# Cross attention and a block-quantised FFN on one core: a new order for the first two batches

## The chip, the cores and the metric

The kernel runs on one core of a Trainium2 chip. The metric is device time in microseconds (us) of one execution. The engines are TensorE (PE in the rows; PEld is its weight load), VectorE (DVE), ScalarE (ACT), GpSimd (POOL) and SyncE (SP, which only issues transfers). Each works through its own instructions in program order and waits at semaphores for the others.

## What is computed

`x` and `ctx` are 8 batches of 128 channels by 256 positions. A layer norm along the positions, a cross attention with 16 heads of 8 channels, a residual, a second layer norm, and an FFN whose inputs and weights are rounded to block formats of 32 elements.

```python
q = einsum('oc,bct->bot', Wq, layernorm(x)) + bq     # k and v likewise, from ctx
dot = einsum('bhdt,bhds->bhts', q, k) / sqrt(8)
mask = target_mask[..., None] * source_mask[..., None, :]
dot = mask * dot - (1 - mask) * 1e6
amap = softmax(dot, axis=-1) * mask
x = x + einsum('bhts,bhds->bhdt', amap, v)
h = layernorm(x)
x = x + mx_linear(silu(mx_linear(h, w_gate)) * mx_linear(h, w_up), w_down)
```

## The kernel before

Queries and keys are made for pairs of batches (four pairs, `p` 0 to 3; `i` is 0 for keys and 1 for queries). `project(p)` on TensorE makes both; `masked_projection` on VectorE adds the bias and masks them into `qk_f`. To multiply float32 values with bfloat16 matmuls, each is split into three parts: `high_part` (ScalarE, a cast), `remainder` (a subtraction), `mid_part` (ScalarE, a cast of the remainder), `low_part` (a subtraction). For pairs 0 and 1 VectorE makes remainders and low parts, for pairs 2 and 3 GpSimd does. `spread` copies the parts by transfers into `qs` and `ks`, where the six products of parts of a head lie on six partitions; rows that carry the mask (`fill`) come through DRAM: VectorE makes them, ScalarE copies four of them, `fill_write` stores them, `fill_rows` reads them back.

The attention runs in steps `k` of 8 units `n` (1 unit: two heads' groups of one batch). Step `k` computes the first scores of batch `k` (`qk1` on TensorE, `max_group` on VectorE, the negative row maxima) and, two steps later (`LAG` 2), the second scores of batch `k - 2` (`qk2`), their exponentials on ScalarE (`probs`) and the products with the values (`values`). Between them lies the shift by the row maximum: `shift_transpose(k-1)` on TensorE at unit 2 of step `k`, `copy_shift(.., 0)` on ScalarE, `shift_remainder` on VectorE at unit 3, `copy_shift(.., 1)` on ScalarE, `shift_lowest` on GpSimd, and three transfers (`shift_rows`) on SyncE into `qs`. `qk2(0, 0)` waits for the last of them; on TensorE it stands ahead of batch 2's first scores.

The values of a pair are four tiles of `project_v(p, n)`, all in the PSUM bank `o_bank[0]`, the first with the bias, which a transfer of GpSimd (`bv_k`) brings. `masked_values(p)` on ScalarE copies them out; the next pair's tiles wait for these copies. Before, one tile stands in each of the units 0 to 15, behind the unit's `qk1`, and the projections of pairs 2 and 3 stand whole in units 7 and 11. VectorE makes the statistics (`statistics`, `moments`) and the normalised rows, GpSimd the reciprocal root (`rstd_of`). Behind the last `rstd_of` GpSimd issues eight small transfers of the mask (`tm_c`), then the parts of pairs 2 and 3, then `shift_lowest(0)`. Meanwhile the FFN's weights are loaded and quantised by VectorE and GpSimd in the free room of steps 1 to 9; the FFN follows from 169 us on.

The order is written out by hand: each engine's block is a list of calls and loops. The lines that set it here are these:

```python
PROJ_UNIT = {7: 2, UNITS + 3: 3}                     # TensorE and VectorE, L218
if 0 <= n - SHIFT_UNIT < 2 and 0 <= k - 1 < B:       # ScalarE, L785
    copy_shift(k - 1, n - SHIFT_UNIT)
```

## Time and profile before

| | before |
|---|---|
| time, median of 2 runs | 233.01 us (231.68 and 234.35) |
| time of the profiled execution | 230.85 us |
| its span, first to last instruction | 229.0 us |
| VectorE busy | 192.0 us, 84% |
| TensorE busy (mean granted clock 0.903) | 162.5 us, 71% |
| GpSimd busy | 148.9 us, 65% |
| ScalarE busy | 127.6 us, 56% |
| moved by transfers | 20.27 MB |

Busy shares are means over the whole span. The chain that ended last is followed back from the last instruction, at each step to what released it; waits are listed by the engine that waited and by what ended the wait.

### The profile page before, as it was taken

The numbers are of one execution on the slowest core, as the hardware profiler recorded it, in microseconds if no ns is written. First come the engines' busy times: TensorE is split into PE (matmuls) and PEld (weight loads), VectorE is DVE, ScalarE is ACT, GpSimd is POOL, SyncE is SP. The second block draws the span as 40 slices with busy tenths as digits, with TensorE's granted clock in tenths as the row PEclk, the third lists the DMA queues.
The fourth block names the chain that finished last, engine by engine and source line by source line (L and its number), as shares of the span: only waits on it lengthen the run. The fifth ranks groups of instructions, "written<-read, shape, count | busy, mean of one in ns | idle before, by whom it ended". The sixth has DMA issues, their size and how long they took to land.

```text
span 229.0 us, 4093 instructions
## 1 busy us (share of the span) xinstructions
PE 162.5 (71%) x1368; PEld 69.1 (30%) x1368; DVE 192.0 (84%) x346; ACT 127.6 (56%) x250; POOL 148.9 (65%) x183
## 2 busy tenths in 40 slices
PE   1644689964989786985998769773983677587374
PEld 0211334431333322431334222221131134345262
DVE  7577699895999999899898999978648998899840
ACT  3433011574688694694697866974774326525432
POOL 4155018764287769887874549899825579698840
PEclk9999999975899999798599997997699779979979
DMA  5679999933637612111111011201212000000002
GB/s 160 176 191 278 306 216 202 285 121 86 191 80 205 214 29 50 31 32 26 32 37 44 27 30 29 50 10 31 52 50 52 27 0 23 24 1 23 23 23 72
DMA packets 21876, 20.27 MB, mean 89 GB/s; under 512 B 4744, under 2 KB 20512, under 8 KB 21856
## 3 DMA queue, kind: packets, MB, share of 16 engines
q1 hardware_dynamic: 20224, 18.49, 31.5%
q0 software_dynamic: 624, 0.93, 1.5%
q10 hardware_dynamic: 1008, 0.60, 1.3%
q8 instruction: 11, 0.18, 0.4%
q14 instruction: 9, 0.07, 0.1%
HBM read 10.96 MB, written 2.56 MB: 59 GB/s over the span
## 4 chain that ended last, share of the span: by engine, by line
PE 25%; DVE 18%; issue 16%; POOL 15%; DMA 9%; ACT 8%; SPq 5%; ACTq 1%; POOLq 0%
DVE negmax L910 9%; PE o_bank L1256 7%; POOL qk_p L570 5%; ACT probs L774 5%; PE s_bank L1230 5%; SPq L295 4%; PE r_bank L1208 3%; PE o_bank L1179 3%; POOL cs L560 2%; DMA sg<-sg 2%; DMA den_c<-att_d 2%; DMA fill_d<-wf 2%; DMA att_d<-o_sb 2%; PE o_bank L1332 2%; PE o_bank L1279 1%
## 5 line engine op out<-in xcount | busy, mean ns | idle before, releaser
L910 DVE TENSOR_REDUCE negmax<-r_bank 128x4 f32<-128x1024 f32 x64 | 77.4, 1213 | 5.6 <-PE r_bank L1208 5.5
L774 ACT ACTIVATE probs<-s_bank 128x512 f32<-128x512 f32 x112 | 61.4, 598 | 19.1 <-PE s_bank L1230 18.3
L1230 PE MATMUL s_bank<-qs,ks 64*128 64x256 bf16 x224 | 41.1, 298 | 15.6 <-ACT probs L774 11.6
L1256 PE MATMUL o_bank<-probs,v_s 128*9 128x256 f32 x512 | 43.8, 417 | 6.4 <-ACT probs L774 4.0
L1208 PE MATMUL r_bank<-ks,qs 64*128 64x256 bf16 x256 | 38.1, 309 | 3.5 <-DMA qs<-qk_p 2.1
L1304 PE MATMUL r_bank<-qk_f,x_qt 128*128 128x512 bf16 x64 | 19.3, 447 | 12.9 <-DVE xn L1024 11.6
L1230 PEld LDWEIGHTS s_bank<-qs,ks 64*128 64x128 bf16 x224 | 14.5, 99 | 41.2 <-ACT probs L774 31.6
L501 POOL TENSOR_TENSOR qk_r<-wf,w_am 128x512 f32<-128x512 f32 x12 | 13.3, 1110 | 11.4 <-DVE w_am L957 11.4
L1208 PEld LDWEIGHTS r_bank<-ks,qs 64*128 64x128 bf16 x256 | 15.5, 100 | 11.6 <-issue 5.0
L728 ACT ACTIVATE sg<-r_bank 128x512 f32<-128x512 f32 x16 | 9.6, 597 | 16.6 <-PE r_bank L1304 16.6
L507 POOL TENSOR_TENSOR qk_r<-qk_r 128x512 f32<-128x512 f32 x12 | 15.3, 1276 | 4.3 <-DVE qk_r L1017 4.3
L560 POOL TENSOR_TENSOR cs<-xn,probs 128x512 f32<-128x512 f32 (+1 forms) x8 | 13.4, 1670 | 6.6 <-DVE probs L957 6.6
L509 POOL TENSOR_TENSOR qk_r<-qk_r 128x512 f32<-128x512 f32 x12 | 15.4, 1287 | 0.9
L570 POOL TENSOR_TENSOR qk_p<-probs 128x1024 bf16<-128x1024 fp8e4 (+1 forms) x8 | 15.5, 1938 | 0.6 <-DVE probs L1033 0.6
L1256 PEld LDWEIGHTS o_bank<-probs,v_s 128*9 128x9 f32 x512 | 7.8, 89 | 24.8 <-ACT probs L774 14.0
L512 POOL TENSOR_TENSOR wf<-qk_r,w_am 128x512 bf16<-128x512 f32 x12 | 13.9, 1160 | 0.9
L636 ACT ACTIVATE v_s<-o_bank,sm_col 128x128 f32<-128x128 f32 x16 | 4.6, 369 | 16.3 <-PE o_bank L1179 16.3
L1304 PEld LDWEIGHTS r_bank<-qk_f,x_qt 128*128 128x128 bf16 x64 | 6.1, 106 | 22.6 <-issue 17.3
L735 ACT ACTIVATE qk_p<-s_bank 128x1024 bf16<-128x1024 bf16 x8 | 8.2, 1024 | 6.9 <-PE s_bank L1317 6.7
L1033 DVE TENSOR_SCALAR probs<-cs 128x1024 fp8e4<-128x1024 f32 x8 | 11.0, 1375 | 1.0 <-POOL cs L560 1.0
L1024 DVE TENSOR_TENSOR xn<-sg,r_bank 128x512 f32<-128x512 f32 x16 | 10.5, 679 | 1.0 <-ACT sg L728 1.0
L436 POOL TENSOR_SCALAR var_e<-mv 128x2 f32<-128x2 f32 x4 | 0.8, 192 | 16.0 <-DVE mv L847 15.9
(122 smaller groups left out, 324.6 us busy)
## 6 DMA issues: line engine op xcount, KB each, us to landing
ks<-qk_p SPq DMA_DIRECT2D x23, 128.0 KB, 2.8
qs<-qk_p SPq DMA_DIRECT2D x23, 128.0 KB, 2.6
att_d<-o_sb SPq DMA_DIRECT2D x32, 36.0 KB
xs<-in_x SPq DMA_DIRECT2D x4, 256.0 KB, 4.3
cs<-in_ctx SPq DMA_DIRECT2D x4, 256.0 KB, 4.4
wf<-in_L_ffn_w_gate SPq DMA_DIRECT2D x1, 1024.0 KB, 14.0
wf<-in_L_ffn_w_up SPq DMA_DIRECT2D x1, 1024.0 KB, 17.0
wf<-in_L_ffn_w_down SPq DMA_DIRECT2D x1, 1024.0 KB, 5.5
```

Source lines behind the costliest of these rows:

```text
L501: gp.tensor_tensor(blocks(w_y[:, c % 2, :]), blocks(wf[:, c, :]), per_block(w_am[:, c, 1, :]), ALU.mult).then_inc(wy_done, 1)
L507: gp.tensor_tensor(w_y[:, c % 2, :], w_y[:, c % 2, :], w_m[:, c % 2, :], ALU.add).then_inc(pool_w, 1)
L509: gp.tensor_tensor(w_y[:, c % 2, :], w_y[:, c % 2, :], w_m[:, c % 2, :], ALU.subtract).then_inc(pool_w, 1)
L512: gp.tensor_tensor(blocks(w_q(c)), blocks(w_y[:, c % 2, :]), per_block(w_am[:, c, 2, :]), ALU.mult).then_inc(wq_done, 1)
L560: gp.tensor_tensor(blocks(y_s[:, b % 2, 0:n]), blocks(inter[:, b % 2, 0:n]), per_block(i_am[:, b, 1, 0:n // MXB]), ALU.mult).then_inc(ys_d ...
L570: gp.tensor_tensor(blocks(i_q[:, b % 2, 0:n]), blocks(i_q8[:, b % 2, 0:n]), per_block(i_am[:, b, 2, 0:n // MXB]), ALU.mult).then_inc(iq_do ...
L774: act.activation(probs[:, u % PR, :, :], s_room(b, n, e).rearrange("p (i t) -> p i t", t=T), ACT.Exp, scale=1.0 / SQRT_HD).then_inc(exp_do ...
L910: ve.tensor_reduce(negmax[:, b % 2, th, :, 2 * g:2 * g + 2], r_bank[m % 2][:, :, :].rearrange("p e (i s) -> p e i s", s=S), op=ALU.max, ax ...
L1208: last = pe.matmul(r_bank[m % 2][:, e, S * i2:S * (i2 + 1)], qs[rows, 2 * h4 + i2, cols_of(b, 128, 128 * th)], ks[rows, 2 * h4 + i2, cols_ ...
L1230: last = pe.matmul(s_room(b, n, e)[:, T * i2:T * (i2 + 1)], ks[rows, 2 * h4 + i2, cols_of(b, 128, 128 * sh)], qs[rows, 2 * h4 + i2, cols_o ...
L1256: last = pe.matmul(o_bank[g // 2][32 * j:32 * j + HD + 1, T * (g % 2):T * (g % 2 + 1)], v_s[:, TH * b + sh, H2 * e + 2 * g + i2, :], probs ...
L1304: last = pe.matmul(r_bank[hf][:, i, :], x_qt[:, th, b * C:(b + 1) * C], w[:, th, 512 * hf:512 * hf + 512], start=(th == 0), stop=(th == TH ...
```

## The change

It lays out the first two steps anew, and two things in all steps. On TensorE the values of pair 0 stand ahead of `project_q(1)` and so ahead of all scores; those of pairs 1 to 3 follow in units 0 to 11. `project` is split into a call for the keys (units 1 and 4 for pairs 2 and 3) and one for the queries (units 3 and 6), all in step 0. VectorE follows with its masked projections, statistics and normalised rows. GpSimd takes the four copies of the fill rows from ScalarE and the remainders and low parts of pair 1 from VectorE; its split of the value bias stands ahead of the transfers of the fill rows. For all of pairs 1 to 3 remainder and low part now alternate for each `i`. SyncE loads pair 3 behind the spreads of pair 1. ScalarE's `copy_shift(.., 1)` moves from unit 3 to unit 4 of each step.

GpSimd from the last two reciprocal roots to the lowest part of batch 0's shift; `var_e`, `rstd`: statistics, `tm_c`: mask, `qk_r`: remainder, `qk_p`: low part, `shift_h`: shift. Before:

```order
L436 TENSOR_SCALAR var_e<-mv 128x2 [waits mv_done]
L438 TENSOR_TENSOR rstd<-var_e,mhalf 128x2 [waits pool]
L486 DMA tm_c<-in_mask_Bx1x_fk 128x1x32 x8
L442 TENSOR_TENSOR qk_r<-qk_f,qk_p 128x512 [waits hi_done] x2
L447 TENSOR_TENSOR qk_p<-qk_r,qk_p 128x512 [waits mid_done] x2
L442 TENSOR_TENSOR qk_r<-qk_f,qk_p 128x512 [waits hi_done] x2
L447 TENSOR_TENSOR qk_p<-qk_r,qk_p 128x512 [waits mid_done] x2
L578 TENSOR_TENSOR shift_h<-shift_r,shift_h 16x256 [waits shift_part]
```

The same place now, from pair 1's last low part to pair 2's two keys and queries; pair 3's four rows like these and the shift follow:

```order
L447 TENSOR_TENSOR qk_p<-qk_r,qk_p 128x512 [waits mid_done]
L436 TENSOR_SCALAR var_e<-mv 128x2 [waits mv_done]
L438 TENSOR_TENSOR rstd<-var_e,mhalf 128x2 [waits pool]
L436 TENSOR_SCALAR var_e<-mv 128x2 [waits mv_done]
L438 TENSOR_TENSOR rstd<-var_e,mhalf 128x2 [waits pool]
L495 DMA tm_c<-in_mask_Bx1x_fk 128x1x32 x8
L442 TENSOR_TENSOR qk_r<-qk_f,qk_p 128x512 [waits hi_done]
L447 TENSOR_TENSOR qk_p<-qk_r,qk_p 128x512 [waits mid_done]
L442 TENSOR_TENSOR qk_r<-qk_f,qk_p 128x512 [waits hi_done]
L447 TENSOR_TENSOR qk_p<-qk_r,qk_p 128x512 [waits mid_done]
```

Pair 1's parts moved ahead of the roots, and each low part now stands ahead of the next remainder.

ScalarE from pair 2's high parts to pair 3's values (`v_s`: copies of values; `shift_h`: the shift). Before:

```order
L622 ACTIVATE qk_p<-qk_f 128x512 [waits k_rd0,kf_done]
L622 ACTIVATE qk_p<-qk_f 128x512 [waits q_rd0,qf_done]
L629 ACTIVATE qk_p<-qk_r 128x512 [waits r_done] x2
L703 ACTIVATE shift_h<-o_bank 16x256 [waits shift_tr]
L636 ACTIVATE v_s<-o_bank,sm_col 128x16x8 [waits smc_done,v_ones,v_proj]
L636 ACTIVATE v_s<-o_bank,sm_col 128x16x8 x3
L703 ACTIVATE shift_h<-shift_r 16x256 [waits shift_rest]
L622 ACTIVATE qk_p<-qk_f 128x512 [waits k_rd1,kf_done]
L622 ACTIVATE qk_p<-qk_f 128x512 [waits q_rd1,qf_done]
L629 ACTIVATE qk_p<-qk_r 128x512 [waits r_done] x2
```

Now:

```order
L628 ACTIVATE qk_p<-qk_f 128x512 [waits k_rd0,kf_done]
L635 ACTIVATE qk_p<-qk_r 128x512 [waits r_done]
L628 ACTIVATE qk_p<-qk_f 128x512 [waits q_rd0,qf_done]
L635 ACTIVATE qk_p<-qk_r 128x512 [waits r_done]
L642 ACTIVATE v_s<-o_bank,sm_col 128x16x8 [waits smc_done,v_ones,v_proj]
L642 ACTIVATE v_s<-o_bank,sm_col 128x16x8 x3
L702 ACTIVATE shift_h<-o_bank 16x256 [waits shift_tr]
L702 ACTIVATE shift_h<-shift_r 16x256 [waits shift_rest]
L628 ACTIVATE qk_p<-qk_f 128x512 [waits k_rd1,kf_done]
L635 ACTIVATE qk_p<-qk_r 128x512 [waits r_done]
L628 ACTIVATE qk_p<-qk_f 128x512 [waits q_rd1,qf_done]
L635 ACTIVATE qk_p<-qk_r 128x512 [waits r_done]
```

High and middle parts alternate, and the first copy of the shift stands behind the copies of pair 2's values; pair 3's parts stand behind the second copy, as before.

TensorE at the head of step 0, as a piece of the difference (`s_bank`: projections, `o_bank`: values, `r_bank`: scores):

```order
-L1165 MATMUL s_bank<-xn,w_t 128x512 [waits qf_done,xn_done]
-L1208 MATMUL r_bank<-ks,qs 128x256 [waits fill_rd,smc_done,q_rd0,k_rd0]
-L1208 MATMUL r_bank<-ks,qs 128x256 x3
-L1176 MATMUL o_bank<-sg 128x512 [waits bv_rows,ones_set,wt_copied]
-L1179 MATMUL o_bank<-w_t,cs 128x128
-L1208 MATMUL r_bank<-ks,qs 128x256 x4
...
+L1180 MATMUL o_bank<-sg 128x512 [waits bv_rows,ones_set,wt_copied]
+L1183 MATMUL o_bank<-w_t,cs 128x128 x4
+L1169 MATMUL s_bank<-xn,w_t 128x512 [waits qf_done,xn_done]
+L1216 MATMUL r_bank<-ks,qs 128x256 [waits fill_rd,smc_done,q_rd0,k_rd0]
```

Pair 0's four tiles and their bias moved from between the scores to ahead of the queries of pair 1.

The diff, cut to these parts:

```diff
-        PROJ_UNIT = {7: 2, UNITS + 3: 3}
...
-                        elif p == 1:
-                            sp.wait_ge(lo0_done, 3 + i)
                         else:
-                            sp.wait_ge(lo_done, 2 * (p - 2) + i + 1)
+                            sp.wait_ge(lo_done, 2 * (p - 1) + i + 1)
...
-            for p in range(2, PAIRS):
-                load_c(p)
-                load_x(p)
-                load_mask(p)
+            load_c(2)
+            load_x(2)
+            load_mask(2)
             spread_pair(1)
+            load_c(3)
+            load_x(3)
+            load_mask(3)
+            sp.wait_ge(fill_wr, 64)
...
+            gp.wait_ge(fill_high, 1)
+            gp.tensor_copy(fill2[:, 0, 0:3:2, :], fill2[:, 0, 1:2, :].to_broadcast([B, 2, T])).then_inc(fills, 1)
+            gp.tensor_copy(fill2[:, 1, 3:6:2, :], fill2[:, 1, 1:2, :].to_broadcast([B, 2, T])).then_inc(fills, 1)
+            gp.wait_ge(fill_mid, 1)
+            gp.tensor_copy(fill2[:, 0, 3, :], fill2[:, 0, 4, :]).then_inc(fills, 1)
+            gp.tensor_copy(fill2[:, 1, 2, :], fill2[:, 1, 4, :]).then_inc(fills, 1)
...
+            for i in range(2):
+                remainder(1, i, 3 + i)
+                low_part(1, i, 3 + i)
             rstd_of(4, 6, 5)
             rstd_of(6, B, 6)
...
                 for i in range(2):
                     remainder(p, i, 2 * p + i + 1)
-                for i in range(2):
                     low_part(p, i, 2 * p + i + 1)
...
-            for i in range(2):
-                high_part(1, i, (kf_done, qf_done)[i])
-                mid_part(1, i)
+            high_part(1, 0, kf_done)
+            mid_part(1, 0)
             masked_values(0)
+            high_part(1, 1, qf_done)
+            mid_part(1, 1)
             masked_values(1)
...
+            for p in range(2, PAIRS):
+                for i in range(2):
+                    high_part(p, i, (kf_done, qf_done)[i])
+                    mid_part(p, i)
+                if p == 2:
+                    masked_values(2)
+                    copy_shift(0, 0)
+                    copy_shift(0, 1)
             masked_values(3)
...
-                    if 0 <= n - SHIFT_UNIT < 2 and 0 <= k - 1 < B:
-                        copy_shift(k - 1, n - SHIFT_UNIT)
+                    if n in (SHIFT_UNIT, SHIFT_UNIT + 2) and 0 <= k - 1 < B:
+                        copy_shift(k - 1, (n - SHIFT_UNIT) // 2)
...
+                    if k == 0 and n in (0, 3):
+                        q = 2 + n // 3
+                        ve.wait_ge(ld_x[q], 16)
+                        statistics(2 * q)
+                        statistics(2 * q + 1)
+                        moments(2 * q, 2 * q + 2)
+                    if k == 0 and n in (2, 5):
+                        q = 2 + n // 5
+                        ve.wait_ge(rstd_done, q + 1)
+                        normalised(2 * q)
+                        normalised(2 * q + 1)
+                    if k == 0 and n in (1, 4):
+                        p = 2 + n // 4
                         masked_projection(p, 0, s_bank[0], k_proj, kf_done)
+                    if k == 0 and n in (3, 6):
+                        p = 2 + n // 6
                         masked_projection(p, 1, s_bank[1], q_proj, qf_done)
...
-            project(1)
+            project_k(1)
+            for n in range(V_TILES):
+                project_v(0, n)
+            project_q(1)
...
+                    if k == 0 and n in (1, 4):
+                        project_k(2 + n // 4)
+                    if k == 0 and n in (3, 6):
+                        project_q(2 + n // 6)
+                    if UNITS * k + n < V_TILES * (PAIRS - 1):
+                        project_v((UNITS * k + n) // V_TILES + 1, (UNITS * k + n) % V_TILES)
```

## Rows read from the trace of the kernel before

**Rows 1.** Busy time by stretch; us, then each engine's busy us (instructions), granted clock, transfers.
```profile
24.07:53.54 29.47, 22.94 (x106) 10.87 (x106) 26.79 (x38) 9.85 (x26) 16.25 (x22) 0.92 0.88 206
...
54.80:107.00 52.20, 42.94 (x480) 16.69 (x480) 49.71 (x91) 37.70 (x73) 36.89 (x36) 0.93 0.38 103
```

**Rows 2.** Waits from 54.8 to 168: who waited for whom, us, times, longest.
```profile
ACT shift_h L703 <- DVE shift_r L919: 11.3, 6, 2.9
...
DVE negmax L910 <- PE r_bank L1208: 2.9, 4, 2.3
```

**Rows 3.** The start, from the chain and the timeline: start, us, what [idle before].
```profile
9.23 4.22 DMA fill_d<-wf
...
20.00 4.94 DMA sg<-sg
...
25.66 0.72 PE o_bank L1179 x2
26.38 0.54 PE r_bank L1208 x4
...
3.73 0.41 DVE L831 CAST wf<-num 8x512 bf16<-8x512 f32 x1
...
5.72 0.63 ACT L652 ACTIVATE wf<-wf 8x512 bf16<-8x512 bf16 x1
...
10.44 0.63 ACT L622 ACTIVATE qk_p<-qk_f 128x512 bf16<-128x512 f32 x1 [2.97 <-issue]
...
26.96 2.49 DVE L910 TENSOR_REDUCE negmax<-r_bank 128x4 f32<-128x1024 f32 x2 [1.67 <-PE r_bank L1208]
```

**Rows 4.** The chain that ended last, from pair 3's high part to the second scores.
```profile
47.12 0.62 ACT qk_p L622
47.81 2.27 POOL qk_r L442 x2
...
52.96 1.80 DMA qs<-shift_h
54.80 0.61 PE s_bank L1230 x2
```

**Rows 5.** Groups: GpSimd 5 to 54, VectorE 24 to 47; count, busy us, mean ns, idle before.
```profile
L442 POOL TENSOR_TENSOR qk_r<-qk_f,qk_p 128x512 f32<-128x512 f32 x4 | 4.5, 1153 | 3.3 <-ACT qk_p L622 3.3
...
L486 POOL DMA_DIRECT2D tm_c<-in_mask_Bx1x_fk x8 | 4.3, 556 | 0.0
...
L910 DVE TENSOR_REDUCE negmax<-r_bank 128x4 f32<-128x1024 f32 x13 | 15.6, 1214 | 2.6 <-PE r_bank L1208 2.5
L860 DVE SCALAR_TENSOR_TENSOR qk_f<-s_bank,bias,tm_b 128x512 f32<-128x512 f32 x4 | 2.9, 743 | 0.1
L864 DVE TENSOR_SCALAR xn<-xs,mv,rstd 128x256 f32<-128x256 f32 x4 | 1.5, 422 | 0.0
L842 DVE BATCH_NORM_STATS2 stats<-xs 128x6 f32<-128x256 f32 x4 | 1.5, 413 | 0.0
L875 DVE TENSOR_TENSOR qk_p<-qk_r,qk_p 128x512 bf16<-128x512 f32 x1 | 0.7, 693 | 0.7 <-ACT qk_p L629 0.7
```

**Rows 6.** Transfers by line: count, KB each, median us from issue to landing.
```profile
xs<-in_x SPq DMA_DIRECT2D x4, 256.0 KB, 4.3
```

**Rows 7.** The timeline where GpSimd, ScalarE and TensorE take turns: start, us, what [idle before].
```profile
35.08 0.69 POOL L438 TENSOR_TENSOR rstd<-var_e,mhalf 128x2 f32<-128x2 f32 x1
...
41.02 2.27 POOL L442 TENSOR_TENSOR qk_r<-qk_f,qk_p 128x512 f32<-128x512 f32 x2 [1.02 <-ACT qk_p L622]
...
45.49 1.14 ACT L636 ACTIVATE v_s<-o_bank,sm_col 128x128 f32<-128x128 f32 x4 [1.28 <-PE o_bank L1179]
...
46.69 0.38 PE L1176 MATMUL o_bank<-sg 3*128 3x512 bf16 x1 [0.91 <-ACT v_s L636]
```

**Rows 8.** The timeline: the projection of keys of pairs 2 and 3, two matmuls each.
```profile
35.75 2.08 PE L1159 MATMUL s_bank<-cs,w_t 128*128 128x512 f32 x2
...
43.25 1.12 PE L1159 MATMUL s_bank<-cs,w_t 128*128 128x512 f32 x2
```

More of the change, by code:

```diff
@@ L478, in _ @@
             gp.dma_start(bv_k[:, :], bv_p[:, :, :]).then_inc(bv_rows, 16)
+            gp.wait_ge(fill_wr, 64)
+            for i in range(2):
+                fill_rows(gp, i, slice(0, PC), fill_rd)
+            rstd_of(2, 4, 3)
+            gp.memset(v_s[:, :, :, HD:HD + 1], 1.0).then_inc(v_ones, 1)
             gp.memset(ident_b[:, :], 0.0).then_inc(pool, 1)
@@ L885, in _ @@
                 statistics(b)
+            moments(2, 4)
+            masked_projection(0, 1, s_bank[1], q_proj, qf_done)
             low_part(0, 0)
-            masked_projection(0, 1, s_bank[1], q_proj, qf_done)
-            moments(2, 4)
             remainder(0, 1)
@@ L894, in _ @@
                 normalised(b)
-            remainder(1, 0)
-            low_part(1, 0)
             masked_projection(1, 1, s_bank[1], q_proj, qf_done)
             ve.memset(o_bank[1][:, :], 0.0).then_inc(o_zero, 1)
-            remainder(1, 1)
-            low_part(1, 1)
             def max_group(b, n):
@@ L1101, in _ @@
                         max_group(k, n)
-                    if k == 0 and n in (2, 4):
-                        ve.wait_ge(ld_x[1 + n // 2], 16)
-                        statistics(2 + n)
-                        statistics(3 + n)
-                    if k == 0 and n in (3, 5):
-                        moments(1 + n, 3 + n)
-                    if k == 0 and n in (6, 7):
-                        ve.wait_ge(rstd_done, n - 3)
-                        normalised(2 * n - 8)
-                        normalised(2 * n - 7)
-                    if UNITS * k + n in PROJ_UNIT:
-                        p = PROJ_UNIT[UNITS * k + n]
+                    if k == 0 and n in (0, 3):
[11 more added lines that the diff above has]
+                        p = 2 + n // 4
                         masked_projection(p, 0, s_bank[0], k_proj, kf_done)
+                    if k == 0 and n in (3, 6):
+                        p = 2 + n // 6
                         masked_projection(p, 1, s_bank[1], q_proj, qf_done)
@@ L1159, in project, with project_q @@
                 pe.matmul(s_bank[0][:, :], w_t[:, 0, :], cs[:, cols], start=True, stop=True).then_inc(k_proj, 1)
+            def project_q(p):
+                cols = slice(PC * p, PC * (p + 1))
                 if p == 0:
@@ L1182, in project_v @@
                     last.then_inc(v_proj, 1)
-            project(0)
+            project_k(0)
+            project_q(0)
             transpose_w(2)
```

56 lines of the change are left out of this document (16 added, 40 removed).

## The prediction

> **What bounds the kernel now.** I read the busy time by stretch first, then the waits, the chain that ended last, and the timeline of the first 56 us; times in the text are us from the start of the profiled span. The change touches almost only what runs before batch 0 meets its second scores (`qk2(0, 0)`), at 54.80 [rows 4]. From there on VectorE is the bound: it is busy 49.7 of the 52.2 us up to 107 [rows 1]. In that later stretch it waits for scores only 2.9 us in all, 2.3 of them at one place, its start [rows 2]. So the question is when `qk2(0, 0)` can begin: by what that moment moves, all that follows moves.
>
> Before it the rows show four losses. ScalarE copies the mask's fill rows from 5.72 on, so the last fill write, issued at 9.23, lands at 13.45, and the first high part of keys runs only at 10.44 [rows 3]. The value bias lands at 24.94, and VectorE's second maximum waits 1.67 us for it, because the value tiles stand between two groups of scores on TensorE [rows 3]. From the first maximum (24.07) to 53.54 VectorE is busy 26.8 of 29.5 us, so it is nearly the bound there too [rows 1]. Then comes the chain to 54.80: high parts of pair 3 on ScalarE, two remainders and two low parts on GpSimd, the lowest shift part, its transfer: 7.7 us from 47.12 [rows 4].
>
> **The change part by part.**
> *Fill copies to GpSimd.* No row shows an 8x512 copy there. The nearest one-input row is ScalarE's 0.63 [rows 3]; a two-input 128x512 on GpSimd is 1.15 [rows 5]. So two large copies and two of half the size cost between 1.9 and 3.5 us; I take 2.3, since a copy reads half of what the two-input row reads. The first rows are marked at 4.14 [rows 3], so the copies end at 6.5 (6.0 to 7.7), where ScalarE's end at about 7.5: writes and the keys' high part come 1.0 sooner. At the upper end nothing is gained.
>
> *Bias of the values.* Its split now stands ahead of the fill transfers on GpSimd, which no longer hold it up; it can be issued at about 10.7 and by its 4.94 us lands near 15.6 [rows 3]. Pair 0's values then run on TensorE before any score, 0.6 and four tiles of 0.72 [rows 3], and `project_q(1)` behind them, 2.1 [rows 8], ends near 21. The 1.67 us wait is gone. The spreads of pair 0 go out 1.0 sooner, so scores can start near 21.6 and the first maximum near 22.2 instead of 24.07: -1.9.
>
> *Pair 1's parts to GpSimd.* VectorE loses four operations of 0.69, two of which stood right ahead of its first maximum; on GpSimd each costs 1.15 [rows 5]. So 2.8 us leave VectorE and 4.6 come to GpSimd, and it is GpSimd that matters: the reciprocal root of batches 4 and 5 is queued behind them, and SyncE holds the loads of pair 3 until pair 1's last low part. From `project_q(1)` at 21: masked 0.74, high 0.62, remainder 1.15, middle 0.62, low 1.15 [rows 4, 5] give 25.3; SyncE sends one spread and the context load (some 0.6 each), so x of pair 3 goes out at 26.4 and lands after 4.3, at 30.7 [rows 6]. By the Trainium skill (GPSIMD Engine Reference, section 4.1 Engine selection) two-input elementwise work belongs on VectorE, GpSimd taking about twice as long. The trace agrees in sign: 1.15 against 0.69 is 1.67 times; at twice, this chain would end 0.5 later and the sum would be 235.8.
>
> *Projections spread over units 1, 3, 4 and 6 of step 0.* VectorE's work is the same in total. Its path to the moments of batches 6 and 7 is four maxima, four statistics and their moments, one masked projection, two normalisations: 4 x 1.2 + 4 x 0.41 + 0.74 + 2 x 0.42 [rows 5], 8.0 us, so 30.2; the load at 30.7 is later and decides. With 1.0 for statistics and moments and 1.0 on GpSimd the reciprocal root is done at T = 32.7. Before, T was 35.77 [rows 7]. So far 3.1 us are won.
>
> *What stands behind T.* Here the order takes back more. GpSimd first issues eight transfers of the mask, 4.3 us [rows 5], then pair 2's parts, now in turn with ScalarE instead of two by two. Before, those 4.3 us were hidden: GpSimd waited another 1.02 us for ScalarE behind them [rows 7]. ScalarE's copies of pair 2's values stand behind pair 2's second middle part, and TensorE's values of pair 3 wait for these copies ahead of unit 1's scores of batch 1. So: 4.3, remainder 1.15, middle 0.7, low 1.15, remainder 1.15, middle 0.7 and value copies 1.14 [rows 5, 7] make T + 10.3. TensorE stood 0.91 us in such a wait before [rows 7]; now VectorE, done with batch 0 at about 40, idles with it until 43.
>
> Then 1.1 for bias, one tile and scores, three maxima 3.6, the shift's remainder 0.4 and its copy 0.5 make T + 15.9. Pair 3's parts are still queued behind that copy on ScalarE and ahead of `shift_lowest(0)` on GpSimd. GpSimd now waits for each middle part, 0.75 twice, so the chain of 7.7 becomes 9.2 [rows 4]. Hence `qk2(0, 0)` at T + 25.1 = 57.8, where it was T + 19.0.
>
> *TensorE's level.* Two matmuls of the first projection took 2.08 at 35.75 and 1.12 at 43.25 [rows 8], the 1.2 and the 2.4 GHz level; the granted column over the whole stretch is 0.92 [rows 1]. Before the long rows at 54.80 (0.61 for two) TensorE had idled [rows 4]; idling behind the value copies I expect it at the lower level in batch 1 too. Bias, tiles, scores and shift transposes on the way then cost about 1.7 more: 59.5. If it is there throughout step 0, TensorE alone needs 8 x 0.54 + 4 x 2.08 + 8 x 0.72 = 18.4 us and the biases for it [rows 3, 8], and the moment is about 60. I take 59.2: **+4.4** against 54.80.
>
> *The shift's copy at unit 4 instead of 3, in each step.* ScalarE waited 11.3 us for the shift remainder in six steps [rows 2]; now two exponentials fill that time. VectorE hardly waits for their scores, so little of it comes back; where the wait was short, the copy and the denominators behind it on SyncE come up to 0.4 later. I take +0.1, with -0.7 and +0.9 as ends.
>
> **Sum.** 230.85 (the profiled execution, span 229.0) + 4.4 + 0.1 = 235.3. The two runs shown lie above it (median 233.01), so I forecast 236.0.
>
> **The rivals.**
> *Forecast, 0.50:* the moment lies at 58.2 to 60.2; 234 to 237.
>
> *A, the loads come early and TensorE is at its upper level, 0.28.* Values and projection now follow each other on TensorE, 5.6 us without a gap, before the first score. If x of pair 3 lands by 29.5, T is 31 and the moment 56.2, at best 55.5: 231.6 to 234, say 232.8. For it: the slow rows ended in the midst of projections [rows 8]. Against: once it is fast, step 0 leaves TensorE waiting. By the Trainium skill (TensorE: Matmul & The Clock Gate, section Why this matters for your kernels) matmuls without gaps keep the clock up and idle gaps drop it; the wait behind the value copies would drop it again.
>
> *B, faster by over 2%, 0.05:* ScalarE's 11.3 us count after all. Then exponentials must hold up VectorE's scores in every step, against its 2.9 us of such waits [rows 2]. All of it would be 224; the limit, 226.2, is passed from 9.1 on.
>
> *C, slower still, 0.17:* the fill copies cost 3.5, the bias and x of pair 3 each land 1 us later, and TensorE is at the lower level throughout: the moment is 61.5 to 63, 237.6 to 239.
>
> **From cases to numbers.** About 2% is what a measurement of this kernel can tell from no change. The limit for slower is 235.5 against 230.85; half of the forecast case and all of C lie beyond: 0.42. Faster is B, 0.05; within 2% is 0.53. The range runs from A's best to C's end with half a us for the higher runs, 231.5 to 239.5; the forecast's own is 234 to 238.
>
> **What would show it.** First maximum near 22.2 and no wait behind it; x of pair 3 landing after VectorE asks for it; eight mask transfers on GpSimd right behind the reciprocal root, then TensorE idle for some 3 us for the value copies and VectorE with it; `qk2(0, 0)` at 58 to 60, 9.2 behind pair 3's first high part; after that the steps as long as before. I am wrong if that moment lies below 55, or if the steps behind it get shorter by over 1 us in all.

## The result and the profile after

| | before | after |
|---|---|---|
| time, median | 232.59 us (26 runs) | 235.63 us (27 runs) |
| ratio to before, 95% interval | 1 | 1.0094 (1.0064 to 1.0124) |
| profiled execution, its own time | 230.85 us | 232.81 us |
| its span, mean granted clock of TensorE | 229.0 us, 0.903 | 230.9 us, 0.882 |
| VectorE / GpSimd busy | 192.0 / 148.9 us | 190.2 / 155.3 us |
| second scores of batch 0 begin | 54.80 us [rows 4] | 60.23 us |

The change makes the kernel 0.9% slower, about 2.2 us: within 2%, though the interval leaves one out. (The ratio is taken over undisturbed executions alone, and below a moment is given only where the profiled execution was one of them; the medians, over all executions, lie further apart.) The profile does not move as one piece: the second scores of batch 0 start 5.4 us later, while the span grows by 1.9 only.

The start, from the timelines of the kernel after by engine (start, us, what, [idle before <- who ended it]); it answers to [rows 3]:

```profile
4.21 1.12 POOL L462 COPY wf<-wf 8x512 bf16<-8x512 bf16 x1 [0.37 <-DVE wf L828]
5.29 0.78 POOL L463 COPY wf<-wf 8x512 bf16<-8x512 bf16 x1
...
6.57 0.58 POOL L466 COPY wf<-wf 8x256 bf16<-8x256 bf16 x1
...
7.23 0.32 ACTq L617 DMA_DIRECT2D fill_d<-wf  x1
...
10.17 0.63 ACT L628 ACTIVATE qk_p<-qk_f 128x512 bf16<-128x512 f32 x1 [3.75 <-issue]
...
10.89 0.59 POOL L479 DMA_DIRECT2D sg<-sg  x1 [0.29 <-POOL sg L476]
...
14.48 0.60 PE L1180 MATMUL o_bank<-sg 3*128 3x512 bf16 x1
...
21.60 0.61 PE L1216 MATMUL r_bank<-ks,qs 64*128 64x256 bf16 x4 [2.42 <-DMA qs<-qk_p]
...
22.25 1.23 DVE L907 TENSOR_REDUCE negmax<-r_bank 128x4 f32<-128x1024 f32 x1 [1.68 <-PE r_bank L1216]
```

The copies now end at 7.15, the first fill write goes out at 7.23 (7.55 before), the values' bias is used at 14.48 (25.08 before), and VectorE's first maximum starts at 22.25 (24.07 before).

While GpSimd copies, VectorE makes the other fill rows, and takes longer for them. Two of its three operations, before and then after:

```profile
4.90 0.41 DVE L835 CAST wf<-den 8x512 bf16<-8x512 f32 x1
5.35 0.41 DVE L837 TENSOR_TENSOR wf<-den,wf 8x256 bf16<-8x256 f32 x1
```

```profile
4.90 0.71 DVE L832 CAST wf<-den 8x512 bf16<-8x512 f32 x1
5.64 0.71 DVE L843 TENSOR_TENSOR wf<-den,wf 8x256 bf16<-8x256 f32 x1
```

From pair 1's spreads to the second scores, from the same timelines; it answers to [rows 4, 7]:

```profile
23.88 3.84 SPq L294 DMA_DIRECT2D qs<-qk_p  x6
...
28.41 0.50 SPq L316 DMA_DIRECT2D xs<-in_x  x1
...
31.97 0.75 DVE L835 BATCH_NORM_STATS2 stats<-xs 128x6 f32<-128x256 f32 x2 [1.99 <-DMA xs<-in_x]
...
33.37 0.70 POOL L438 TENSOR_TENSOR rstd<-var_e,mhalf 128x2 f32<-128x2 f32 x1
34.01 4.26 POOL L495 DMA_DIRECT2D tm_c<-in_mask_Bx1x_fk  x8
38.29 1.17 POOL L442 TENSOR_TENSOR qk_r<-qk_f,qk_p 128x512 f32<-128x512 f32 x1
...
44.21 0.60 PE L1180 MATMUL o_bank<-sg 3*128 3x512 bf16 x1 [1.69 <-ACT v_s L642]
...
46.12 2.49 DVE L907 TENSOR_REDUCE negmax<-r_bank 128x4 f32<-128x1024 f32 x2 [2.34 <-PE r_bank L1216]
...
50.65 0.41 ACT L702 ACTIVATE shift_h<-shift_r 16x256 bf16<-16x256 f32 x1 [1.75 <-DVE shift_r L916]
50.98 0.61 ACT L628 ACTIVATE qk_p<-qk_f 128x512 bf16<-128x512 f32 x1
...
57.70 0.66 POOL L584 TENSOR_TENSOR shift_h<-shift_r,shift_h 16x256 bf16<-16x256 f32 x1
...
60.23 0.60 PE L1238 MATMUL s_bank<-qs,ks 64*128 64x256 bf16 x2 [6.10 <-DMA qs<-shift_h]
```

SyncE issues pair 1's twelve spreads in one row from 20.04 to 27.72, and x of pair 3 behind them. VectorE waits for this x. The last reciprocal root, called the root from here on, ends at 34.07. The eight mask transfers, pair 2's parts, the value copies, the shift copy and pair 3's parts then follow one another to 60.23. VectorE's longest wait stands at the end of this chain:

```profile
61.31 1.22 DVE L907 TENSOR_REDUCE negmax<-r_bank 128x4 f32<-128x1024 f32 x1 [5.34 <-PE r_bank L1216]
```

Busy time by stretch of the kernel after; it answers to [rows 1] (us, busy us of PE, PEld, DVE, ACT, POOL with counts, granted clock, transfers):

```profile
22.25:60.23 37.98, 22.31 (x97) 9.48 (x97) 26.05 (x37) 9.21 (x23) 18.16 (x24) 0.63 0.73 169
```

VectorE's work here is much as it was (26.8 us in [rows 1]), but spread over 38 us. TensorE's granted clock over this stretch is 0.63. The 0.92 of [rows 1] is no fair measure against it: in that stretch the four matmuls of a group of scores took 0.61 us, as at the lower level, from 22.67 to 35.22 although the column says 1.00 there. The plain difference lies in batch 1's scores, which ran at the upper level before (first line) and run at the lower one now (second):

```profile
41.21 0.39 PE L1208 MATMUL r_bank<-ks,qs 64*128 64x256 bf16 x4
```

```profile
45.47 0.61 PE L1216 MATMUL r_bank<-ks,qs 64*128 64x256 bf16 x4
```

Behind that moment, to the last shift remainder, the steps are shorter. The same view of the kernel before, then of the kernel after:

```profile
54.80:148.15 93.35, 76.91 (x860) 29.44 (x862) 88.38 (x166) 70.09 (x138) 65.67 (x75) 0.91 0.28 72
```

```profile
60.23:151.36 91.13, 76.57 (x862) 28.90 (x862) 88.09 (x167) 71.74 (x138) 65.67 (x75) 0.98 0.28 74
```

The stretch is 2.2 us shorter, with the clock granted at 0.98 instead of 0.91, and another 1.3 in the tail behind it (80.85 and 79.54 us). The waits behind the moment (who <- whom: us, times, longest), two more of the kernel before and then three of the kernel after that answer to [rows 2]:

```profile
PEld s_bank L1230 <- ACT probs L774: 31.6, 48, 2.6
...
DVE den_c L929 <- DMA den_c<-att_d: 3.2, 5, 1.0
```

```profile
PEld s_bank L1238 <- ACT probs L771: 15.9, 34, 0.8
...
ACT shift_h L702 <- DVE shift_r L916: 3.1, 4, 1.1
...
DVE den_c L926 <- DMA den_c<-att_d: 2.0, 4, 1.0
```

ScalarE's waits for the shift remainder fell from 11.3 us to 3.1, TensorE's for ScalarE's exponentials by half, and VectorE's for the denominators (`den_c`) from 3.2 to 2.0.

### The profile page after: what moved, and what is told of

Its sections match the earlier page's. It is cut to its first block, busy times and chain, and to the rows that moved or that the text cites. A ratio compares the mean times of both kernels' runs of the same rounds, so it can differ in the third digit from the quotient of the medians.

```text
span 230.9 us, 4094 instructions
## 1 busy us (share of the span) xinstructions
PE 162.4 (70%) x1368; PEld 67.6 (29%) x1368; DVE 190.2 (82%) x342; ACT 127.3 (55%) x246; POOL 155.3 (67%) x191
## 4 chain that ended last, share of the span: by engine, by line
DVE 33%; POOL 17%; issue 17%; PE 9%; SPq 8%; ACT 6%; DMA 6%; ACTq 1%; POOLq 1%
DVE negmax L907 14%; SPq L294 6%; POOL qk_p L576 4%; DMA den_c<-att_d 4%; PE o_bank L1264 3%; ACT probs L771 3%; DVE xn L1021 2%; POOL qk_r L442 2%; POOL tm_c L495 2%; DVE w_am L939 2%; DMA tm_b<-in_mask_Bx1x_fk 2%; DVE probs L1030 2%; POOL qk_p L447 1%; POOL shift_h L584 1%; DVE w_am L946 1%
## 5 line engine op out<-in xcount | busy, mean ns | idle before, releaser
L907 DVE TENSOR_REDUCE negmax<-r_bank 128x4 f32<-128x1024 f32 x64 | 77.4, 1211 | 10.3 <-PE r_bank L1216 10.2
L771 ACT ACTIVATE probs<-s_bank 128x512 f32<-128x512 f32 x112 | 62.6, 593 | 22.3 <-PE s_bank L1238 21.3
L1238 PE MATMUL s_bank<-qs,ks 64*128 64x256 bf16 x224 | 39.7, 285 | 7.8 <-DMA qs<-shift_h 6.1
L1264 PE MATMUL o_bank<-probs,v_s 128*9 128x256 f32 x512 | 41.3, 396 | 5.2 <-ACT probs L771 3.3
L1216 PE MATMUL r_bank<-ks,qs 64*128 64x256 bf16 x256 | 31.8, 303 | 14.1 <-DVE negmax L907 11.2
L1312 PE MATMUL r_bank<-qk_f,x_qt 128*128 128x512 bf16 x64 | 19.8, 456 | 12.0 <-DVE xn L1021 11.3
L1238 PEld LDWEIGHTS s_bank<-qs,ks 64*128 64x128 bf16 x224 | 14.7, 96 | 30.6 <-ACT probs L771 15.9
L1216 PEld LDWEIGHTS r_bank<-ks,qs 64*128 64x128 bf16 x256 | 10.7, 98 | 27.6 <-DVE negmax L907 20.4
L635 ACT ACTIVATE qk_p<-qk_r 128x512 bf16<-128x512 f32 x8 | 5.0, 630 | 17.1 <-POOL qk_r L442 15.7
L1030 DVE TENSOR_SCALAR probs<-cs 128x1024 fp8e4<-128x1024 f32 x8 | 12.7, 1584 | 1.0 <-POOL cs L566 1.0
L442 POOL TENSOR_TENSOR qk_r<-qk_f,qk_p 128x512 f32<-128x512 f32 x6 | 7.0, 1165 | 7.7 <-ACT qk_p L628 7.7
L1169 PE MATMUL s_bank<-xn,w_t 128*128 128x512 f32 x8 | 6.4, 889 | 7.6 <-DVE xn L865 7.6
```

What stands on the lines that cost most here:

```text
L771: act.activation(probs[:, u % PR, :, :], s_room(b, n, e).rearrange("p (i t) -> p i t", t=T), ACT.Exp, scale=1.0 / SQRT_HD).then_inc(exp_do ...
L907: ve.tensor_reduce(negmax[:, b % 2, th, :, 2 * g:2 * g + 2], r_bank[m % 2][:, :, :].rearrange("p e (i s) -> p e i s", s=S), op=ALU.max, ax ...
L1030: ve.tensor_scalar(i_q8[:, b % 2, :], y_s[:, b % 2, :], ACT_MAX, -ACT_MAX, ALU.min, ALU.max, saturate=False).then_inc(iq8_done, 1)
L1216: last = pe.matmul(r_bank[m % 2][:, e, S * i2:S * (i2 + 1)], qs[rows, 2 * h4 + i2, cols_of(b, 128, 128 * th)], ks[rows, 2 * h4 + i2, cols_ ...
L1238: last = pe.matmul(s_room(b, n, e)[:, T * i2:T * (i2 + 1)], ks[rows, 2 * h4 + i2, cols_of(b, 128, 128 * sh)], qs[rows, 2 * h4 + i2, cols_o ...
L1264: last = pe.matmul(o_bank[g // 2][32 * j:32 * j + HD + 1, T * (g % 2):T * (g % 2 + 1)], v_s[:, TH * b + sh, H2 * e + 2 * g + i2, :], probs ...
```

## The experiments

"Moment" is the start of the second scores of batch 0 in the run's profile, and the front is all that runs ahead of it; ratios are to the kernel before, run on the same chip.

| kernel | ratio (95%) | moment | moment to last shift remainder |
|---|---|---|---|
| before | 1 | 54.80 | 93.35 |
| after | 1.0094 (1.0064 to 1.0124) | 60.23 | 91.13 |
| after, shift copy at unit 3 | 1.0199 (1.0143 to 1.0255) | 61.31 | 94.21 |
| before, shift copy at unit 4 | 0.9958 (0.9892 to 1.0024) | 58.18 | 91.28 |
| the same, second time | 0.9895 (0.9855 to 0.9934) | 55.89 | 91.00 |
| after, loads of pair 3 early | 1.0033 (0.9989 to 1.0078) | 58.85 | 91.19 |
| after, mask transfers late | 1.0138 (1.0065 to 1.0212) | 60.62 | 92.08 |
| after, both of these | 0.9999 (0.9940 to 1.0059) | 57.85 | 92.46 |
| after, pair 3's parts early | 0.9857 (0.9799 to 0.9914) | 54.72 | 93.70 |
| after, parts two by two | 0.9971 (0.9914 to 1.0028) | | |
| after, these three moves | 0.9807 (0.9748 to 0.9865) | 51.51 | 93.04 |
| after, all four moves | 0.9730 (0.9670 to 0.9790) | | |
| after, all four, mask transfers in the middle | 0.9675 (0.9601 to 0.9748) | 49.50 | 92.65 |
| before, unit 4 and lowest part first | 0.9857 (0.9794 to 0.9920) | 53.10 | 95.18 |

"These three" are the early loads, the late mask transfers and the early parts; the fourth is two by two. Where the parts come early the second scores start while VectorE still has maxima of batch 1 to do, so the last column is then no length of the steps.

**The shift's copy, undone and alone.**

```diff
-                    if n in (SHIFT_UNIT, SHIFT_UNIT + 2) and 0 <= k - 1 < B:
-                        copy_shift(k - 1, (n - SHIFT_UNIT) // 2)
+                    if 0 <= n - SHIFT_UNIT < 2 and 0 <= k - 1 < B:
+                        copy_shift(k - 1, n - SHIFT_UNIT)
```

> The changed kernel with one part undone: the second shift copy of each step on ScalarE back at unit 3 (all else as changed). In the profiles the second scores of batch 0 began 5.43 us later after the change (60.23 against 54.80), but the span grew by 1.9 only, so 3.5 us came back behind that moment. Theory P (the prediction's term for this part, +0.1): the copy's place is worth nothing, the 3.5 us came from something else; this run is within 0.7 us of the changed kernel, ratio to before 1.007 to 1.013. Theory S (ScalarE's 11.3 us of waits for the shift remainder did count, through outputs and denominators that VectorE waits for): the 3.5 us are lost again, ratio 1.020 to 1.026. The moment stays at 60 us by both, since the part acts behind it only.

The kernel before with the two lines exchanged the other way, run twice:

> The kernel before with that one part of the change alone: the second shift copy of each step at unit 4 instead of 3. Theory P: no change, ratio 0.997 to 1.003. Theory S: the steps behind 54.80 get some 2 to 3.5 us shorter, ratio 0.985 to 0.991. Theory C (the 3.5 us came back because the late moment left TensorE's clock at its upper level in the later steps, granted 1.00 in all of them after the change, 0.77 to 0.89 in three of them before): no change here either, and the shift copy at unit 3 in the changed kernel costs nothing.

> The kernel before with only the second shift copy of each step at unit 4, a second time, because the first left its size open (0.9958, from 0.989 to 1.002, while the profile has the part behind the second scores 3.4 us shorter and the part ahead of them 3.4 us later, with the same program there). Theory S: the part behind is shorter in every execution and the part ahead was late by chance; ratio 0.987 to 0.991, and the profile has again about 91.3 us from the second scores to the last shift remainder, against 93.4 before. Theory P: no change, 0.997 to 1.003.

Undone in the changed kernel it costs 1.05% or 2.4 us (1.0 to 3.9 by the two intervals). Alone in the kernel before it gains 0.4% in one run, whose interval takes in no change, and 1.05% in the other; weighted by their intervals that is 0.9%, 2.1 us (1.3 to 2.8). Theory S holds, theory P falls. Theory C, that the late moment shortened the steps by way of the clock, falls too as the cause: with the copy back at unit 3 the moment is later still (61.31) and the steps are long again. The stretch of the kernel after with the copy at unit 3, and its waits:

```profile
61.31:155.52 94.21, 76.26 (x854) 28.58 (x858) 89.05 (x167) 70.09 (x137) 65.43 (x75) 0.92 0.27 72
```

```profile
ACT shift_h L702 <- DVE shift_r L916: 12.0, 6, 3.4
...
DVE den_c L926 <- DMA den_c<-att_d: 3.2, 5, 1.0
```

And the kernel before with the copy at unit 4, in its second run:

```profile
55.89:146.89 91.00, 77.37 (x858) 28.87 (x858) 88.28 (x166) 71.73 (x137) 65.75 (x75) 0.95 0.28 74
```

```profile
ACT shift_h L703 <- DVE shift_r L919: 3.1, 4, 1.1
...
DVE den_c L929 <- DMA den_c<-att_d: 1.5, 3, 0.9
```

With the copy at unit 3 ScalarE waits 11 to 12 us for the remainder and VectorE 3.2 us for the denominators; in these runs at unit 4 it is 3.1 and 1.5 to 2.0. The granted clock of the stretch goes with it here (0.91 and 0.92 against 0.95 to 0.98), but the fastest kernel below has the copy at unit 4 and 0.91. One such place, ScalarE's timeline of the kernel before and then after:

```profile
90.69 0.42 ACT L703 ACTIVATE shift_h<-shift_r 16x256 bf16<-16x256 f32 x1 [2.63 <-DVE shift_r L919]
```

```profile
95.66 0.41 ACT L702 ACTIVATE shift_h<-shift_r 16x256 bf16<-16x256 f32 x1 [1.08 <-DVE shift_r L916]
```

While ScalarE stands there it makes no exponentials, and TensorE, which waits for them, stands too (the 31.6 and 15.9 us above). How this reaches VectorE is shown in part only. The steps from one shift remainder to the next, from batch 1 to batch 7, with the granted clock of each:

| step | before (unit 3) | after, back at unit 3 | after (unit 4) | before, unit 4, second time |
|---|---|---|---|---|
| 1 | 13.56, 1.00 | 13.57, 1.00 | 13.59, 1.00 | 13.56, 1.00 |
| 2 | 14.76, 1.00 | 15.60, 0.89 | 14.26, 1.00 | 14.25, 1.00 |
| 3 | 16.13, 0.89 | 16.05, 1.00 | 15.97, 1.00 | 15.97, 0.89 |
| 4 | 14.62, 0.77 | 13.71, 0.88 | 13.71, 1.00 | 13.71, 1.00 |
| 5 | 14.61, 1.00 | 14.75, 1.00 | 13.92, 1.00 | 13.88, 1.00 |
| 6 | 12.53, 0.86 | 12.55, 0.91 | 12.53, 1.00 | 12.52, 0.91 |
| all | 86.21 | 86.23 | 83.98 | 83.89 |

In both pairs the six steps are 2.2 to 2.3 us longer with the copy at unit 3. In steps 2 and 5 of the kernel before this is 1.2 us with the clock at 1.00 on both sides. Another 0.9 stand in step 4 of the kernel before, and step 2 is 0.8 longer again in the changed kernel at unit 3 than in the kernel before, both at a lower clock. Whether ScalarE's waits brought the clock down is not shown: steps 3 and 6 ran at a lower clock too and lost next to nothing, and five other profiles at unit 4 have step 4 at 0.88 and 14.1 to 14.3 us. Of the profiles with a moment in the table, the ten at unit 4 have 83.9 to 85.2 us for the six steps.

VectorE's waits for denominators make 1.2 to 1.7 of the 2.2 to 3.2 us by which the stretches differ. That late exponentials cause these waits is argued, not shown: in step 5 VectorE goes on with the denominators 4.4 us behind the remainder at either unit (121.01 to 125.40 before, 124.91 to 129.33 after). The tail's 1.3 us are not the copy's: with the copy back at unit 3 the tail was 79.38, with it at unit 4 in one profile 80.95.

**Pair 3's loads ahead of pair 1's spreads.**

```diff
-            spread_pair(1)
             load_c(3)
             load_x(3)
             load_mask(3)
+            spread_pair(1)
```

> The changed kernel with context, x and mask of pair 3 loaded ahead of pair 1's twelve spreads on SyncE, as before the change, instead of behind them. In the changed kernel these twelve issues take 7.7 us in a row (20.04 to 27.72), x of pair 3 is issued at 28.41 and VectorE waits 1.99 us for it up to 31.97. Theory 1 (SyncE's row of issues, not GpSimd's parts, made the last reciprocal root late): VectorE's wait is gone, the root is done near 32.1 instead of 34.07, the second scores of batch 0 begin near 58.3, ratio to before about 1.001. Theory 2 (the moment has slack of its own, or the late spreads of pair 1 cost as much as is won): the root moves, the time does not, ratio 1.007 to 1.012.

VectorE's timeline of this kernel at the statistics of pair 3, no wait ahead of them:

```profile
30.63 0.74 DVE L835 BATCH_NORM_STATS2 stats<-xs 128x6 f32<-128x256 f32 x2
```

The root ends at 32.72 instead of 34.07, the moment comes at 58.85 instead of 60.23, and the ratio falls by 0.6%, 1.4 us. That is theory 1, one for one, though the intervals overlap. The profiles of the new front that have a moment in the table bear this out: the root ended at 34.1 to 36.7 in the four with the loads behind the spreads, and at 32.4 to 33.6 in the four with the loads ahead.

**The mask transfers behind pair 2's parts,** alone and with the early loads: the loop over `tm_c` moves into the loop over pairs, behind pair 2's last low part.

> The changed kernel with the eight mask transfers of GpSimd (4.26 us) moved from behind the last reciprocal root to behind pair 2's parts. Prediction's step: they lie on the path in full, 4.3 us. Theory 1 (reading the changed kernel's trace): pair 2's parts then start at 34.1 instead of 38.29, but the second remainder must wait for the masked projection of queries at 36.3, and TensorE, which waits 1.69 us for the value copies, is busy until 42.5 anyway; so the second scores of batch 0 come only 1.7 us earlier, near 58.5, ratio to before about 1.002. Theory 2 (they count in full): moment near 56, ratio about 0.991. Theory 3 (VectorE's masked projections bound it): no gain, 1.007 to 1.012.

> The changed kernel with pair 3's loads ahead of pair 1's spreads and the eight mask transfers behind pair 2's parts. The mask transfers alone gave no gain (1.014), but in that profile x of pair 3 took 6.8 us to land and VectorE waited 3.5 us for it; here the load is issued 8 us sooner and nobody waits for it, so the transfers' own price can be read against the run with the loads alone (1.003, second scores at 58.85, 26.1 us behind the last reciprocal root). If they lie on the path in full (the prediction's 4.3): 0.985. If TensorE and the second masked projection cover half of it: the distance is about 24, ratio 0.994 to 0.997. If nothing: 1.003.

Alone it showed no gain, and its profile says why the comparison is poor: x of pair 3, issued at 27.77, landed at 34.57, and VectorE waited 3.5 us for it. The distance from the root to the moment is a better measure. It is 26.1 to 26.2 us in the three profiles whose order behind the root is the change's, whenever the root came, and 24.25 (33.60 to 57.85) and 23.95 in the two with only the transfers moved there. So some 2 of the 4.3 us come back in the profile; of time, with the early loads in both, it is 0.3%, which the intervals don't tell from nothing. The next work in line covers the rest, and that work got longer: VectorE's normalisations of pair 3 take 1.99, against 1.35 with the early loads alone and 0.83 in the kernel after, see below.

**Pair 3's parts ahead of the shift copies on ScalarE.**

```diff
                 if p == 2:
                     masked_values(2)
-                    copy_shift(0, 0)
-                    copy_shift(0, 1)
+            copy_shift(0, 0)
+            copy_shift(0, 1)
             masked_values(3)
```

> The changed kernel with pair 3's high and middle parts on ScalarE ahead of batch 0's two shift copies instead of behind them (GpSimd's order is left). In the changed kernel ScalarE is free from 44.15 to 48.53 and GpSimd from 44.35 to 51.66, while pair 3's projection is ready at 41.07. Theory 1 (the order of these queues, not the work in them, holds up the second scores): the parts run from 44.2, GpSimd ends them near 50.9, the lowest shift part follows the second shift copy at about 51, and the second scores begin near 53.8 instead of 60.23. VectorE's wait of 5.34 us there goes, and no more than that can be won there: ratio to before about 0.987. Theory 2 (VectorE's maxima of batch 1 or the shift's remainder set the moment whatever the parts do): the moment stays above 58, ratio 1.003 to 1.012.

The ratio is 0.9857 against the expected 0.987: the largest single gain, 5.5 us (4.0 to 7.0). The parts run while TensorE and VectorE work through batch 1's scores. GpSimd's timeline:

```profile
50.43 1.15 POOL L447 TENSOR_TENSOR qk_p<-qk_r,qk_p 128x512 bf16<-128x512 f32 x1 [0.74 <-ACT qk_p L635]
51.93 0.66 POOL L584 TENSOR_TENSOR shift_h<-shift_r,shift_h 16x256 bf16<-16x256 f32 x1 [0.35 <-ACT shift_h L702]
```

VectorE's, where it waited 5.34 us in the kernel after, and nothing here:

```profile
55.55 2.34 DVE L907 TENSOR_REDUCE negmax<-r_bank 128x4 f32<-128x1024 f32 x2
```

So what held the second scores was the order of ScalarE's queue, not the work. The kernel before has that order too, but there it costs little: pair 3's masked projections end at 46.45 and the first high part starts at 47.12. The change brought that end forward to 41.07 and left the first high part standing until 50.98.

**Two by two again.** ScalarE's two high parts of a pair, then its two middle parts; GpSimd's remainders and low parts likewise.

> The changed kernel with the parts of pairs 2 and 3 two by two again, as before (ScalarE: both high parts, then both middle parts; GpSimd: both remainders, then both low parts). The prediction put the turns at 1.5 us for pair 3 and some 1.9 ahead of pair 2's value copies. If that is right, the value copies begin near 41.3 instead of 43.03 and pair 3's parts take 5.2 us from the first high part to the last low part instead of 6.8, the second scores of batch 0 begin near 57, 3.2 us sooner, ratio to before 0.995 to 0.997. If TensorE and VectorE hold the front anyway, only pair 3's 1.5 us show: ratio 1.003.

The ratio is 0.9971, 2.9 us less than the changed kernel's (1.4 to 4.4). The sum of the prediction's two terms for the turns, 1.5 and 1.9, lies within that. The kept profile, of an execution of 234.90 us, shows only the first of them: pair 3's parts take 5.2 us there instead of 6.8, but the value copies begin 9.4 us behind the root against 9.0 in the kernel after, since VectorE's normalisations of pair 3 took 3.10 us and the projection of queries came late. That the turns cost 1.9 ahead of the value copies is not shown.

**The moves together, and two more.**

> The changed kernel with three moves together: pair 3's loads ahead of pair 1's spreads on SyncE, the eight mask transfers of GpSimd behind pair 2's parts, pair 3's parts on ScalarE ahead of batch 0's shift copies. If the three waits lie one behind another on one path, their gains add: 5.3 for the parts, 1.4 for the loads, 2.2 for the mask transfers (the distance from the last reciprocal root to the second scores was 26.2 us in the changed kernel and 24.0 with the transfers moved), 8.9 us off, ratio to before 0.97 to 0.975. If the first already uncovers VectorE as the bound of the front, the others add little: ratio 0.983 to 0.99.

The ratio is 0.9807, between the two cases, and its interval overlaps that of the early parts alone. The early parts uncover VectorE as the bound of the front, but not all the way: from its first maximum to the moment it is busy 25.1 of 28.9 us here, and 24.5 of 31.9 with the early parts alone.

> The changed kernel with the loads of pair 3 ahead of pair 1's spreads, the mask transfers behind pair 2's parts, pair 3's parts ahead of the shift copies, and the parts of both pairs two by two. Without the last move it gave 0.981, and VectorE's waits in its front were 1.3, 0.5 and 0.5 us behind the value copies. If these waits come from the parts taken in turn, up to 2 us more: ratio 0.973 to 0.977. If they come from TensorE's lower clock level there (weights and matmuls of values and scores), no more than 0.5 us: 0.979 to 0.982.

The ratio is 0.9730, the first case by its number, though the interval overlaps that of the three moves. In the last run the mask transfers go between pair 2's remainders and its low parts:

```diff
                 for i in range(2):
                     remainder(p, i, 2 * p + i + 1)
+                if p == 2:
+                    for b in range(B):
+                        gp.dma_start(tm_c[:, b, :], ...
                 for i in range(2):
                     low_part(p, i, 2 * p + i + 1)
-                if p == 2:
-                    for b in range(B):
-                        gp.dma_start(tm_c[:, b, :], ...
```

> The run with all four moves, its eight mask transfers moved once more: between pair 2's remainders and low parts instead of behind them. VectorE's two normalisations of pair 3 took 0.83 us in the changed kernel, where GpSimd issues transfers at that moment, and 1.9 to 3.1 us in the runs where GpSimd's remainders and low parts run at that moment. If GpSimd's elementwise work is what holds them, they take 0.7 to 0.9 again here, the second masked projection of queries comes 1.3 us sooner, and the ratio to before falls from 0.973 to 0.968. If not (the normalisations wait for something else), they take 2 us here too and the ratio stays at 0.971 to 0.977. If what holds the front is TensorE's values and scores behind it, the normalisations are short and the ratio stays all the same.

VectorE's normalisations of pair 3 start at 34.77 both in the run with three moves and in the last one. First the one with three moves, VectorE and GpSimd:

```profile
34.77 1.98 DVE L866 TENSOR_SCALAR xn<-xs,mv,rstd 128x256 f32<-128x256 f32 x2
```

```profile
34.29 1.15 POOL L447 TENSOR_TENSOR qk_p<-qk_r,qk_p 128x512 bf16<-128x512 f32 x1 [0.74 <-ACT qk_p L636]
35.40 1.20 POOL L442 TENSOR_TENSOR qk_r<-qk_f,qk_p 128x512 f32<-128x512 f32 x1
```

Then the last run:

```profile
34.77 0.73 DVE L868 TENSOR_SCALAR xn<-xs,mv,rstd 128x256 f32<-128x256 f32 x2
```

```profile
34.62 4.33 POOL L499 DMA_DIRECT2D tm_c<-in_mask_Bx1x_fk  x8
```

Beside GpSimd's two-input operations they take 1.98, beside its issues of transfers 0.73: the expected 0.7 to 0.9. The issues are not always harmless, though. In the kernel with the early loads alone the same two took 1.35 beside them:

```profile
35.13 1.35 DVE L865 TENSOR_SCALAR xn<-xs,mv,rstd 128x256 f32<-128x256 f32 x2
```

```profile
32.67 4.22 POOL L495 DMA_DIRECT2D tm_c<-in_mask_Bx1x_fk  x8
```

The ratio, 0.9675, is the expected one too, but its interval overlaps that of 0.9730, so the gain in time is not shown. It is the lowest ratio of the study, 3.2% under before and 4% under the change as it was.

**The kernel before with unit 4 and the lowest part of batch 0's shift ahead of pair 3's parts on GpSimd.**

> The kernel before with two moves: the second shift copy of each step at unit 4, and on GpSimd the lowest shift part of batch 0 ahead of pair 3's remainders and low parts instead of behind them. The first is worth 2.4 us by the pair of runs with and without it in the changed kernel. The second takes 4.5 us of GpSimd's work out of the chain to the second scores of batch 0, but VectorE waits only 2.3 us there, and ScalarE's exponentials still stand behind pair 3's middle parts, so at most 2.3 us come of it: ratio 0.98. If exponentials behind the middle parts hold the start, only the shift copy counts: 0.988 to 0.992.

The ratio is 0.9857, between its two cases. Against unit 4 alone (0.9895 and 0.9958) the second move's worth stays open.

## Why the prediction was right, and where not

The forecast was 236.0 and 235.63 was measured, but that closeness is luck. The sum stood on a profiled execution of 230.85 us and added 4.5; the kernel before has a median of 232.59 over its 26 runs, and the change adds 2.2. One term of the sum was right in size, one was wrong, and the low reference made up for it.

**The moment, +4.4: right in size.** With the shift's copy at unit 3 in both kernels, so that only the front differs, the ratio is 1.0199: +4.6 us (3.3 to 5.9). The two profiles say +5.4, because the front varies from one execution to the next. The same program ahead of the moment gave 54.80, 55.89 and 58.18 in three profiles of the old front, the last with the bias landing after 6.28 us instead of 4.94 and the fill copies, behind the query weights on ScalarE, at 7.34 instead of 5.72; the new front gave 60.23 and 61.31 in two.

Step by step:
- *Fill copies, 2.3 us ending at 6.5:* mis-sized. They took 3.06 and ended at 7.15, inside the bounds (3.5, 7.7); writes and high part came 0.3 sooner, not 1.0. The sum had nothing for VectorE beside them: its three operations on fill rows took 0.71, 0.71 and 0.60 us instead of 0.41 each, in all eight profiles of the new front with a moment, and ended only at 6.89. (The old copies' 5.72 was early as well: in three other profiles of the old front they began at 6.9 to 7.3.)
- *Bias and first maximum:* the bias was issued at 10.89 (10.7 forecast), the first scores came at 21.60 (21.6), the maximum at 22.25 (22.2), with no wait for the bias behind it. The numbers are right, and in part by luck. The spreads of pair 0 began 0.3 sooner, not 1.0, and the scores still came 1.1 sooner; in seven other profiles of the new front the maximum came at 22.6 to 23.8. What held the maximum before was VectorE's own last low part of pair 1, at 23.47, more than the scores, which had begun at 22.67.
- *Pair 1's parts on GpSimd set the load of pair 3:* the wrong queue. They ended at 24.34, sooner than the forecast 25.3, and one spread was counted behind them; but SyncE had twelve issues of 0.64 us to make and was late by itself. x went out at 28.41 (26.4), was there at 31.97 (30.7); the root ended at 34.07 (32.7). With the loads ahead of these issues it ended at 32.72. By the Trainium skill (GPSIMD Engine Reference, section 4.1 Engine selection) two-input work is about twice as slow there. It was 1.15 against 0.69 again, and did not set this load.
- *Behind the root (T, its end):* the value copies were done at T + 10.1 (10.3 forecast); TensorE idled 1.7 and VectorE 2.3 (some 3); pair 3's chain took 9.25 (9.2); the moment came at T + 26.2, between the 25.1 and the 26.8 with TensorE at its lower level. That is right, and TensorE's level with it: the scores of batch 1 took 0.61, and 0.63 was granted over the front. That the eight mask transfers lie on the path in full was right as a sum and wrong as a price: moved away they give some 2 us, since other work is then late.

**The shift's copy at unit 4, +0.1 (-0.7 to +0.9): wrong, outside its own bounds.** It is worth -2.1 to -2.4 us. The step that failed is "VectorE hardly waits for their scores, so little of it comes back". It looked at one way for ScalarE's wait to reach VectorE and not at others: exponentials also feed values, outputs and denominators, for which VectorE waited 3.2 us in the same answer that gave 2.9 for scores; and TensorE stands still for ScalarE. The runs show the worth of the copy's place, and about half of it in steps at equal clock; which of these ways carries it stays open. Rival B (ScalarE's 11.3 us count) was right in kind at a fifth of its full size; it had 0.05, and the prediction's own sign of being wrong, "if the steps behind it get shorter by over 1 us in all", came true.

So the change is two. Its new front loses 4.6 us. Undone one at a time, the turns give back 2.9, the late loads 1.4 and the mask transfers some 2 in the profile, against 1.8 won by the first maximum. That these add up to about the loss is no proof of the split, since each has an interval of over 1 us and moving pair 3's parts alone gives back 5.5. Its moved copy wins 2.1 to 2.4, in the old front as in the new.

**Rival A** had its premise for a while: `project_q(1)` at 18.06 took 1.12 us, TensorE's upper level. But its loads came late, not early, and by the projection at 38.21 (2.07) the level was the lower one. **C** did not come: the moment was 60.2, not 61.5 (61.3 in the second profile of the new front).

## What to carry over

Follow an off-path engine's long wait to every consumer of what it then makes late, outputs and denominators as well as the next matmul, before pricing it at nothing. When work moves to another engine, count the issues of every queue it passes: here SyncE's twelve issues set the load, not the slower arithmetic. Look, too, at what the other engines do beside it: GpSimd's copies cost VectorE 0.8 us at the start. In an engine's queue work that is ready goes ahead of an instruction that waits for a far chain: moving pair 3's parts ahead of two small copies was worth 5.5 us.
